# Column sums and copies of the transposed norm on ScalarE, key-weight split behind the second unit's decoding, in a two-layer cross-attention kernel

## Chip, cores and metric

One core of a Trainium2 chip. The metric is the device time of one execution of the whole kernel in microseconds (us), the median over runs. Engines: TensorE (PE, its weight loads PEld), VectorE (DVE), ScalarE (ACT), GpSimd (POOL), SyncE (SP, which issues all DMAs here).

## The reference, cut to what matters

Two layers on x (2 x 256 tokens, width 512) with a context ctx (2 x 512 tokens, width 512); each sublayer is x = x + f(layernorm(x)).

```python
# layer 0, first sublayer: a product of quantised matrices
q1, q2 = fake_quant(layernorm(x)), fake_quant(ctx)      # clip(round(x / s + z), 0, 255), then (q - z) * s
x = x + matmul(q1, q2)
# layer 0, second sublayer: a gated feed-forward with 4-bit weights, width 1792
g, u = layernorm(x) @ Wg.T, layernorm(x) @ Wu.T         # Wg = NF4_CODE[codes] * absmax, in blocks of 64
x = x + (silu(g) * u) @ Wd.T
# layer 1: cross-attention on ctx and x, 32 heads, 8 key heads; then 4 shared and 16 routed experts
k, v = kv @ Wk, kv @ Wv                                 # kv = context and own tokens; k is rms-normed
```

## The kernel before

Everything runs on one core with semaphores between hand-ordered engine programs; each engine's instructions run in the order in which its program lists them. Products of layer 1 are made in two f16 parts of each factor ("hi" from ScalarE, the rest "lo" from VectorE), with three matmuls for each product.

The stretch that matters is the first layer. While the inputs load, the context and the value weights are cast and split, and x is normed and quantised. TensorE then transposes the quantised x, makes the first context tile's values (`project_ctx_values(z)`: 24 matmuls into two PSUM banks), the row sums, and for both batches b the **column sums** of the quantised context (bank 4 + b, line 791) and the quantised product (line 799). VectorE corrects the product with both sums (lines 1249 to 1266): line 1255 reads the column sums out of PSUM into `xn[:, b]`, scaled by `qp[:, 2:3]`, and lines 1264 and 1266 add it to each token tile and to x. TensorE meanwhile makes the values of context tiles 1 and 2; tile 2 uses banks 4 and 5, and so waits for `colsum_read`. Then VectorE norms x again (`layernorm()`, its last line is 1156), and TensorE transposes the norm into banks 0 to 3 (`transpose_ln`, line 741). The **copies of the transposed norm** into `xnT32` are shared: ScalarE copies tiles k = 0 and 2 (line 577, counted by `ln_hi`) and VectorE k = 1 and 3 (line 1318, counted by `ln_ready`). TensorE makes context tile 3's values in other banks, and waits for both counts ahead of tile 4, which uses banks 0 and 1.

The feed-forward's 1792 columns are 14 units. A unit u has three weight blocks of 128 x 512, decoded from codes by six ScalarE curves (`curves`, line 504) and six VectorE terms (`combine_term`, line 1187, each in two halves). TensorE's order for a pair of units (`pair`, line 835): gate and up product of the even unit (`gate_up`, line 809, 16 matmuls), a context job, down product (`down`, line 816), gate and up product of the odd unit, a context job, down product. The context jobs of pair 0 are the values of context tiles 6 and 7; from pair 1 on they are the keys of context tile i - 1 (`project_keys`, which needs both parts of the key weights) and their transposes (line 829). `gate_up(u)` waits until VectorE has combined all terms of unit u; `down(u)` waits for `h_ready`, VectorE's product of the activated gate and the up product (`activate`, line 1274).

VectorE's order for pair i (line 1292): the six terms of unit 2i + 1, with `activate(2i)` between them (for pair 0 behind the third term), and for pair 0 the low part of context tile 6 behind the fifth; then the six terms of unit 2i + 2 with `activate(2i + 1)` behind the fifth; then the low part of the keys, or of context tile 7. Ahead of pair 0 stands **the split of the key weights** (`split_weights(wk32, ...)`, line 1325: four instructions of line 1193, each waiting for one of ScalarE's four copies into `w_k[0]`). SyncE loads codes and absmax rows for later units as the buffers come free, on the counts of curves and of terms; the second layer's first weights are loaded when the last unit is combined.

ScalarE's order ahead of pair 0: the values' high part of context tile 0, the four key-weight copies (128 x 1024 each), the first two curves of unit 0, tile 1, a curve, tile 2, three curves, two copies of the transposed norm, tile 3, then unit 1's curves between tiles 4 and 5.

Of the kernel before, what the change touches and what calls it, by code (L numbers as in the profile page):

```python
# [18 lines left out]
TOK, D, NB = 512, 512, 2  # L19
CTX = 512  # L20
TT, KD = TOK // P, D // P
# [59 lines left out]
def bass_xattn_ffn_two_layers(nc, x, ctx, ctx_t, quant, codes, absmax, wk, wv, wq, wo, norms,  # L81
# [6 lines left out]
    with ctxs:  # L88
# [352 lines left out]
        def _(act):  # L441
# [97 lines left out]
            def ctx_values_hi(z):  # L539
                values_hi(z, ctx_values(0, z), VALUE_BANKS[z])  # L540
# [25 lines left out]

            ctx_values_hi(0)
            act.wait_ge(wk_loaded, 16)
            for k in range(KD):
# [6 lines left out]
            curves(0, 0, range(3, NC))  # L576
            for k in range(0, KD, 2):
                act.wait_ge(ln_transposed, k + 1)
                copy(xnT32[:, k, :], LN_BANK0[k], 1.0, ln_hi)
# [150 lines left out]
        def _(pe):  # L730
# [135 lines left out]
            project_ctx_values(3, 2)  # L866
            pe.wait_ge(ln_hi, 2)
            pe.wait_ge(ln_ready, 2)
            project_ctx_values(4, 0)
# [11 lines left out]
            def normed(k):  # L881
                pe.wait_ge(ln_hi, 2 + k + 1)
                pe.wait_ge(ln_ready, 2 + k + 1)

# [176 lines left out]
            def expert_in(e, c):  # L1061
                pe.wait_ge(ew_hi, e + 1)
                pe.wait_ge(ew_split, e + 1)

                wait_past(pe, e_h_ready, e - 1)
                for j, done in ((0, e_gate_done), (1, e_up_done)):

                    def input_split(k):

                        if isinstance(e, int) and e == 0 and j == 0:  # L1070
                            pe.wait_ge(ln_hi, 2 + KD + k + 1)
                            pe.wait_ge(ln_ready, 2 + KD + k + 1)

                    product(bank[4 + 2 * (c % 2) + j], lambda a, k: e_w[c][a][:, k * 2 * P + j * P:k * 2 * P + (j + 1) * P],
                            lambda b, k: xnT[b][:, k, :], range(KD), done, wait_for=input_split)
# [27 lines left out]
        def _(dve):  # L1103
            step = Steps(dve, dve_step)
            vec = nc.vector
# [147 lines left out]
            for b in range(NB):  # L1253
                dve.wait_ge(colsum_done, b + 1)
                vec.tensor_scalar(xn[:, b, :], bank[4 + b], qp[:, 2:3], None, ALU.mult).then_inc(colsum_read, 1)
                for t in range(2 * b, 2 * b + 2):
# [35 lines left out]
            def pair(i, last=False):  # L1292
                with_keys = not isinstance(i, int) or i > 0
                for d in range(TERMS):
                    combine_term(i, 1, d)
                    if d == (4 if with_keys else 2):
                        activate(2 * i, 0)
                    if d == 4 and not with_keys:
                        ctx_values_lo(6)
                norm = key_rms(i - 1) if with_keys else iter(())  # L1300
                for d in range(TERMS):
# [13 lines left out]
            combine_term(0, 0, 0)  # L1315
            for k in range(1, KD, 2):
                dve.wait_ge(ln_transposed, k + 1)
                vec.tensor_copy(xnT32[:, k, :], LN_BANK0[k]).then_inc(ln_ready, 1)
            combine_term(0, 0, 1)
# [4 lines left out]
            ctx_values_lo(5)  # L1324
            split_weights(wk32, w_k, wk_hi, wk_split)
            dve.wait_ge(norms_loaded, 16)
# [23 lines left out]
            def ln_lo(done, banks):  # L1350
                for k in range(KD):
                    dve.wait_ge(ln_hi, done + k + 1)
                    vec.tensor_tensor(xnT[1][:, k, :], banks[k], xnT[0][:, k, :], ALU.subtract).then_inc(ln_ready, 1)

            ln_lo(2, LN_BANK1)
            run(key_rms(CT - 1, 1))
# [159 lines left out]
            run(back)  # L1516
            ln_lo(2 + KD, LN_BANK2)
            expert_lo(1, 1)
# [139 lines left out]
```

## Time and profile before

| what | value |
|---|---|
| median of 3 runs | 964.33 us (963.97 to 965.97) |
| the profiled execution | 961.18 us |
| its span | 959.0 us |
| TensorE busy | 887.4 us, 93% |
| VectorE busy | 764.8 us, 80% |
| ScalarE busy | 636.8 us, 66% |
| GpSimd busy | 220.2 us, 23% |

The rows come from one profiled execution; its own time is the span and what lies around it. Times in the trace count from the span's start. Matmuls overlap their neighbours, so the start of the next row tells when TensorE was free. A bracket at a row's end is the idle time of that engine before it, and what ended it.

### The profile page before, as it was taken

The page shows a single profiled execution, that of the slowest core. Times are in us where ns is not written, and L with a number is a line of the kernel's source. Part 1 is how long each engine was busy: PE and PEld are TensorE (multiplying, and loading weights), DVE is VectorE, ACT ScalarE, POOL GpSimd, SP SyncE. Part 2 cuts the span into 40 slices and gives each one's busy share as a digit, 9 for nine tenths or more (in the row PEclk, how much of TensorE's full clock was granted, in tenths as well). Part 3 has the DMA queues.
Part 4 walks back from the last instruction along what each step waited for, and adds up shares of the span by engine and source line. Part 5 has one row for each costly group of instructions (what it writes and reads, how often), then busy time and mean ns, then how long its engine had stood idle before and what let it go on. Part 6 is the DMA issues. An engine that isn't in the chain of part 4 may idle for free.

```text
span 959.0 us, 14228 instructions
## 1 busy us (share of the span) xinstructions
PE 887.4 (93%) x4248; PEld 422.0 (44%) x4248; DVE 764.8 (80%) x1366; ACT 636.8 (66%) x936; POOL 220.2 (23%) x147
## 2 busy tenths in 40 slices
PE   2898999999999878999999999999999879999998
PEld 1443444444454434444544444454544334444443
DVE  7999999999585567888788788878778876777776
ACT  6766989897276578777787777877777815333331
POOL 0000000000000035545445454454545500000000
PEclk9999999999999979999999999999999998999999
DMA  8532343342110039886877677678669762233301
GB/s 328 172 94 84 114 132 101 101 126 66 44 66 1 0 76 188 137 165 140 175 156 157 126 166 157 127 162 162 127 131 184 150 180 66 99 100 113 111 4 44
DMA packets 222212, 115.86 MB, mean 121 GB/s; under 512 B 203232, under 2 KB 203232, under 8 KB 222176
## 3 DMA queue, kind: packets, MB, share of 16 engines
q1 hardware_dynamic: 222176, 115.41, 51.0%
q8 instruction: 19, 0.31, 0.1%
q14 instruction: 17, 0.14, 0.0%
HBM read 64.01 MB, written 1.05 MB: 68 GB/s over the span
## 4 chain that ended last, share of the span: by engine, by line
issue 58%; POOL 21%; PE 17%; DVE 2%; ACT 1%; DMA 1%; POOLq 0%; SPq 0%; DVEq 0%; ACTq 0%
POOL arena L437 21%; PE psum L751 17%; ACT arena L443 1%; DMA arena<-wo 1%; DVE arena L1434 0%; DVE arena L1525 0%; POOLq L436 0%; DVE arena L1156 0%; SPq L372 0%; ACT arena L684 0%; DVE arena L1367 0%; DVE row_max L1407 0%; DVE bn L1139 0%; DVE arena L1426 0%; DVE arena L1534 0%
## 5 line engine op out<-in xcount | busy, mean ns | idle before, releaser
L751 PE MATMUL psum<-arena 128*128 128x512 f16 x2640 | 601.2, 381 | 31.9 <-DVE arena L1361 8.9
L751 PEld LDWEIGHTS psum<-arena 128*128 128x128 f16 (+1 forms) x2640 | 254.8, 98 | 345.3 <-issue 48.5
L437 POOL TENSOR_TENSOR arena<-arena 128x768 f16<-128x768 f32 x128 | 218.7, 1709 | 549.3 <-ACT arena L443 549.3
L443 ACT ACTIVATE arena<-arena 128x768 f16<-128x768 f32 (+2 forms) x220 | 193.4, 898 | 100.7 <-DVE arena L1531 72.5
L684 ACT ACTIVATE arena<-psum,neg_max,rq_now 128x768 f32<-128x768 f32 x128 | 126.9, 991 | 83.0 <-DVE neg_max L1416 81.4
L1407 DVE TENSOR_REDUCE row_max<-psum 128x1 f32<-128x768 f32 x128 | 122.1, 954 | 50.4 <-PE psum L976 49.5
L1187 DVE SCALAR_TENSOR_TENSOR arena<-arena 128x768 f32<-128x768 f32 x168 | 148.4, 952 | 2.3 <-ACT arena L504 2.2
L975 PE MATMUL psum<-arena 128*128 (+1 forms) x384 | 133.4, 383 | 1.3 <-ACT arena L684 1.1
L504 ACT ACTIVATE arena<-arena,curve_b 128x1536 f32<-128x1536 int32 (+1 forms) x84 | 127.8, 1566 | 5.2 <-DVE arena L1187 4.4
L443 ACT ACTIVATE arena<-psum 128x512 f16<-128x512 f32 (+3 forms) x126 | 72.6, 585 | 73.6 <-PE psum L751 62.5
L976 PE MATMUL psum<-arena 128*128 (+1 forms) x384 | 105.5, 275 | 0.0
L809 PE MATMUL psum<-arena 128*128 128x512 f32 x224 | 98.5, 593 | 2.6 <-DVE arena L1187 2.6
L1434 DVE SCALAR_TENSOR_TENSOR arena<-psum,inv_sum,arena 128x512 f32<-128x512 f32 x128 | 95.4, 745 | 4.6 <-PE psum L751 2.6
L809 PEld LDWEIGHTS psum<-arena 128*128 128x128 f32 x224 | 42.5, 190 | 56.2 <-issue 51.9
L1439 DVE SCALAR_TENSOR_TENSOR arena<-arena 128x1536 f16<-128x1536 f32 x20 | 35.1, 1757 | 35.2 <-ACT arena L443 35.2
L975 PEld LDWEIGHTS psum<-arena 128*128 (+1 forms) x384 | 37.6, 98 | 45.6 <-ACT arena L684 3.5
L1525 DVE SCALAR_TENSOR_TENSOR arena<-psum,combine,arena 128x512 f32<-128x512 f32 x80 | 54.3, 744 | 0.0
L816 PE MATMUL psum<-arena 128*128 128x512 f32 x112 | 51.0, 598 | 1.3 <-DVE arena L1274 1.3
L976 PEld LDWEIGHTS psum<-arena 128*128 (+1 forms) x384 | 37.7, 98 | 14.2
L1416 DVE TENSOR_SCALAR neg_max<-row_max,rq_now 128x1 f32<-128x1 f32 x128 | 27.4, 214 | 6.4 <-DVE rq_v L1382 1.2
L1367 DVE SCALAR_TENSOR_TENSOR arena<-arena 128x1024 f16<-128x1024 f32 x16 | 20.2, 1260 | 15.1 <-ACT arena L443 15.1
L816 PEld LDWEIGHTS psum<-arena 128*128 128x128 f32 x112 | 20.7, 190 | 24.3 <-issue 20.1
(125 smaller groups left out, 550.5 us busy)
## 6 DMA issues: line engine op xcount, KB each, us to landing
arena<-experts SPq DMA_DIRECT2D x20, 768.0 KB, 4.4
arena<-codes SPq DMA_DIRECT2D x14, 768.0 KB, 6.1
arena<-absmax SPq DMA_DIRECT2D x28, 384.0 KB, 5.0
arena<-wq SPq DMA_DIRECT2D x8, 1024.0 KB, 6.2
arena<-wo SPq DMA_DIRECT2D x16, 512.0 KB, 4.5
arena<-ctx_t SPq DMA_DIRECT2D x2, 1024.0 KB, 10.7
arena<-wv SPq DMA_DIRECT2D x2, 1024.0 KB, 12.8
arena<-ctx SPq DMA_DIRECT2D x2, 1024.0 KB, 15.0
```

The source lines that it names most:

```text
L437: pool.tensor_tensor(lo, probs[n % 2], hi, ALU.subtract).then_inc(probs_split, 1)
L443: nc.scalar.activation(o, i, ACT.Copy, scale=scale).then_inc(done, 1)
L504: nc.scalar.activation(target[name], source[name], ACT.Abs if name == "bend" else ACT.Square, scale=CURVES[name][0], bias=curve_b[:, f:f + ...
L684: nc.scalar.activation(probs[n % 2], SCORE[n % 2], ACT.Exp, scale=rq_now[:, h * TT + s:h * TT + s + 1], bias=neg_max[:, n % 4:n % 4 + 1], ...
L751: m = nc.tensor.matmul(o, lhs(a, k), rhs(b, k), start=first and n == 0, stop=last and n == total - 1)
L809: m = nc.tensor.matmul(o, w0[b][:, c + k * P:c + (k + 1) * P], xnT32[:, k, :], start=k == 0, stop=k == KD - 1)
L816: m = nc.tensor.matmul(DOWN[t], h0[b][:, t * P:(t + 1) * P], w0[b][:, 2 * D:3 * D], start=first, stop=True, skip_group_check=True)
L975: nc.tensor.matmul(o[:, 0:CTX], q, key_head(KTc[kb], g, b * CTX, CTX), start=p == 0, stop=p == parts - 1)
L976: m = nc.tensor.matmul(o[:, CTX:KEYS], q, key_head(KTl[kb], g, b * (KEYS - CTX), KEYS - CTX), start=p == 0, stop=p == parts - 1)
L1187: vec.scalar_tensor_tensor(o[:, r], in0[:, r], scalar, in1[:, r], op0, op1).then_inc(terms_combined, 1)
L1407: return step.did(vec.tensor_reduce(row_max[:, c], SCORE[n % 2], AX, ALU.max))
L1434: vec.scalar_tensor_tensor(x_res[:, s, :], PROJ[h % 2], inv_sum[:, c:c + 1], x_res[:, s, :], ALU.mult, ALU.add)\
```

## The change

ScalarE reads the column sums out of PSUM, right behind the high part of context tile 0 and ahead of the key-weight copies, and makes all four copies of the transposed norm. VectorE loses both. Its split of the key weights moves from ahead of pair 0 to the middle of pair 0, between the last term of unit 1 and the first term of unit 2. The counts of `ln_hi` and `ln_ready` in the later waits are adapted. No DMA and no matmul is changed.

```diff
@@ ScalarE
             ctx_values_hi(0)
+            for b in range(NB):
+                act.wait_ge(colsum_done, b + 1)
+                copy(xn[:, b, :], bank[4 + b], qp[:, 2:3], colsum_read)
             act.wait_ge(wk_loaded, 16)
...
-            for k in range(0, KD, 2):
+            for k in range(KD):
                 act.wait_ge(ln_transposed, k + 1)
                 copy(xnT32[:, k, :], LN_BANK0[k], 1.0, ln_hi)
@@ TensorE
             project_ctx_values(3, 2)
-            pe.wait_ge(ln_hi, 2)
-            pe.wait_ge(ln_ready, 2)
+            pe.wait_ge(ln_hi, KD)
             project_ctx_values(4, 0)
@@ VectorE
             for b in range(NB):
-                dve.wait_ge(colsum_done, b + 1)
-                vec.tensor_scalar(xn[:, b, :], bank[4 + b], qp[:, 2:3], None, ALU.mult).then_inc(colsum_read, 1)
                 for t in range(2 * b, 2 * b + 2):
                     dve.wait_ge(qprod_done, t + 1)
                     dve.wait_ge(colsum_read, b + 1)
@@ VectorE, pair(i)
                     if d == 4 and not with_keys:
                         ctx_values_lo(6)
+                if not with_keys:
+                    split_weights(wk32, w_k, wk_hi, wk_split)
                 norm = key_rms(i - 1) if with_keys else iter(())
...
             combine_term(0, 0, 0)
-            for k in range(1, KD, 2):
-                dve.wait_ge(ln_transposed, k + 1)
-                vec.tensor_copy(xnT32[:, k, :], LN_BANK0[k]).then_inc(ln_ready, 1)
             combine_term(0, 0, 1)
...
             ctx_values_lo(5)
-            split_weights(wk32, w_k, wk_hi, wk_split)
```

## Rows read from the trace of the kernel before

**Rows 1.** Page, parts 1 and 2: busy times, and granted clock in 40 slices

```profile
PE 887.4 (93%) x4248; PEld 422.0 (44%) x4248; DVE 764.8 (80%) x1366; ACT 636.8 (66%) x936; POOL 220.2 (23%) x147
...
PEclk9999999999999979999999999999999998999999
```

**Rows 2.** Timeline of TensorE: start, duration, line, operation, tile, count [idle before]

```profile
31.05 1.03 PE L791 MATMUL psum<-arena 128*128 128x512 bf16 x4
...
33.64 10.52 PE L751 MATMUL psum<-arena 128*128 128x512 f16 x48
45.72 1.97 PE L741 MATMUL psum<-ident,arena 128*128 128x128 f32 x16 [1.56 <-DVE arena L1156]
47.53 15.70 PE L751 MATMUL psum<-arena 128*128 128x512 f16 x72
63.07 7.03 PE L809 MATMUL psum<-arena 128*128 128x512 f32 x16
69.94 5.34 PE L751 MATMUL psum<-arena 128*128 128x512 f16 x24
75.53 3.67 PE L816 MATMUL psum<-arena 128*128 128x512 f32 x8 [0.25 <-DVE arena L1274]
81.84 7.13 PE L809 MATMUL psum<-arena 128*128 128x512 f32 x16 [2.65 <-DVE arena L1187]
...
94.00 3.60 PE L816 MATMUL psum<-arena 128*128 128x512 f32 x8
...
121.16 3.70 PE L816 MATMUL psum<-arena 128*128 128x512 f32 x8 [0.35 <-DVE arena L1274]
...
148.06 3.70 PE L816 MATMUL psum<-arena 128*128 128x512 f32 x8
```

**Rows 3.** Timeline of VectorE, same stretch

```profile
31.55 0.75 DVE L1255 TENSOR_SCALAR arena<-psum,qp 128x512 f32<-128x512 f32 x1
32.42 0.75 DVE L1264 SCALAR_TENSOR_TENSOR arena<-psum,row_term,arena 128x512 f32<-128x512 f32 x1
...
43.75 1.92 DVE L1156 TENSOR_SCALAR arena<-arena,mv,ln_r 128x512 f32<-128x512 f32 x4
...
49.71 1.28 DVE L1318 COPY arena<-psum 128x512 f32<-128x512 f32 x2
...
64.51 4.62 DVE L1193 SCALAR_TENSOR_TENSOR arena<-arena 128x1024 f16<-128x1024 f32 x4
...
79.97 10.51 DVE L1187 SCALAR_TENSOR_TENSOR arena<-arena 128x768 f32<-128x768 f32 x12
90.39 0.69 DVE L1274 SCALAR_TENSOR_TENSOR arena<-psum,arena 128x512 f32<-128x512 f32 x1
...
97.75 8.78 DVE L1187 SCALAR_TENSOR_TENSOR arena<-arena 128x768 f32<-128x768 f32 x10 [2.23 <-ACT arena L504]
...
123.01 1.41 DVE L1289 SCALAR_TENSOR_TENSOR arena<-psum,w_qk,arena 128x512 f16<-128x512 f32 x2 [0.17 <-ACT arena L536]
```

**Rows 4.** Timeline of ScalarE, the same

```profile
28.95 3.90 ACT L443 ACTIVATE arena<-arena 128x1024 f16<-128x1024 f32 x4
...
44.20 0.60 ACT L443 ACTIVATE arena<-psum 128x512 f16<-128x512 f32 x1 [1.99 <-PE psum L751]
44.70 4.64 ACT L504 ACTIVATE arena<-arena,curve_b 128x1536 f32<-128x1536 int32 x3
49.24 1.68 ACT L443 ACTIVATE arena<-psum 128x512 f32<-128x512 f32 x3
...
63.77 4.50 ACT L504 ACTIVATE arena<-arena,curve_b 128x1536 f32<-128x1536 int32 x3
```

**Rows 5.** Waits of ScalarE from 34 to 45: total, times, longest

```profile
ACT arena L443 <- PE psum L751: 5.2, 4, 2.0
```

**Rows 6.** Windows from 336 to 344: busy of each engine, then TensorE's granted clock

```profile
336.00:340.00 4.00, 2.64 (x16) 1.38 (x17) 1.57 (x3) 2.94 (x3) 0.00 (x0) 0.50 0.00 0
340.00:344.00 4.00, 3.30 (x11) 1.13 (x10) 3.94 (x6) 1.93 (x3) 0.93 (x1) 0.50 0.02 4
```

More of the change, by code:

```diff
@@ L881, in normed @@
             def normed(k):
-                pe.wait_ge(ln_hi, 2 + k + 1)
-                pe.wait_ge(ln_ready, 2 + k + 1)
+                pe.wait_ge(ln_hi, KD + k + 1)
+                pe.wait_ge(ln_ready, k + 1)
             def project_queries(h, o, ks=range(KD), wait_for=lambda k: None):
@@ L1070, in input_split @@
                         if isinstance(e, int) and e == 0 and j == 0:
-                            pe.wait_ge(ln_hi, 2 + KD + k + 1)
-                            pe.wait_ge(ln_ready, 2 + KD + k + 1)
+                            pe.wait_ge(ln_hi, 2 * KD + k + 1)
+                            pe.wait_ge(ln_ready, KD + k + 1)
                     product(bank[4 + 2 * (c % 2) + j], lambda a, k: e_w[c][a][:, k * 2 * P + j * P:k * 2 * P + (j + 1) * P],
@@ L1351, in ln_lo @@
                 for k in range(KD):
-                    dve.wait_ge(ln_hi, done + k + 1)
+                    dve.wait_ge(ln_hi, KD + done + k + 1)
                     vec.tensor_tensor(xnT[1][:, k, :], banks[k], xnT[0][:, k, :], ALU.subtract).then_inc(ln_ready, 1)
-            ln_lo(2, LN_BANK1)
+            ln_lo(0, LN_BANK1)
             run(key_rms(CT - 1, 1))
@@ L1516, in _ @@
             run(back)
-            ln_lo(2 + KD, LN_BANK2)
+            ln_lo(KD, LN_BANK2)
             expert_lo(1, 1)
```

## The prediction

> **What bounds the kernel now.** I read the page first: TensorE is busy for 93% of the span [rows 1], so only TensorE's waits can be won. The change touches the first 100 us, so I then read each engine's own timeline there and looked for stretches in which TensorE's next row doesn't follow its last one. After the 48 value matmuls that start at 33.64 it waits 1.56 us for the layer norm's last write, before the transposes at 45.72; after the down projection of unit 0 (75.53) it waits 2.65 us for VectorE's decoding of unit 1 and starts the gate product at 81.84; and it waits 0.25 and 0.35 us for an h from VectorE at 75.53 and 121.16 [rows 2]. From 94.00 on it runs back to back but for 0.35 us in every second pair of units, where h comes late from VectorE: 121.16 shows it, three pairs do it, and the one after it, at 148.06, doesn't [rows 2]. So until about 90 us VectorE sets the pace, and after that TensorE does, with VectorE a few tenths behind. What TensorE gains by 94.00 should stay to the end, as everything later starts from semaphores.
>
> **Part 1: the column sums.** VectorE has two tensor_scalars of 0.75 us in the chain of the layer norm's input, the first from 31.55 to the next row at 32.42 [rows 3]. ScalarE makes them now. Its price isn't in the trace for a scale held in a tile; the nearest rows are its PSUM-to-SBUF copies, three in 1.68 us, 0.56 each [rows 4]. The first sum's matmuls are over well before 31.55, the second's at 31.05 + 1.03 = 32.08 [rows 2], so the sums are read by about 30.1 and 32.7; VectorE wants them at 31.6 and, four instructions of 0.75 later, at 34.5. The chain shortens by 32.42 - 31.55 = 0.87 and by about 0.8: 1.65 us. The last normed tile moves from 43.75 + 1.92 = 45.67 [rows 3] to 44.0. TensorE is free at 45.72 - 1.56 = 44.16 [rows 2], so all 1.56 us of its wait go, and no more: what is late next is TensorE's own work.
>
> What queues behind the new wait: ScalarE's queue is in order, so its four key-weight copies (3.90 us from 28.95 [rows 4]) start at about 32.75, and the first curves and the value copies with them, 3.8 us late. Nobody wants the key weights before the keys' product, behind the gate product of unit 2. In the value copies from 34 to 45 ScalarE waits four times for TensorE, 5.2 us in all [rows 5], 1.99 of it right before 44.20 [rows 4], so it is on time again there. The curves of unit 0 that VectorE wants first, 2.4 us behind the norm's last tile at 44.0, are ready near 42.3. Cost nothing, with 1.4 us of cover; without it every us late would be one on the copies of part 2.
>
> **Part 2: the transposed norm.** Now ScalarE copies tiles 0 and 2 from 49.24, behind three curves (44.70, 4.64 us), and VectorE tiles 1 and 3 in 1.28 us from 49.71 [rows 3, 4]. After: four by ScalarE at 0.55 each, 49.24 to about 51.45, for its start is set by the curves, which hang on the value copy at 44.20 and don't move. The transposes start at 44.16, the third value tile at 47.53 - 1.56 = 45.97, and its 24 matmuls end 5.2 us later (72 in 15.70 [rows 2]), at 51.2. The fourth tile needs banks 0 and 1 and waits for all four copies, until 51.5, where it stood at 47.53 + 5.2 = 52.75. So of 1.56 us some 0.3 is given back: **1.25 us** remain at the gate product of unit 0 (63.07 goes to 61.8). VectorE meanwhile runs out of work: it saves 1.65 + 1.28 us but waits for ScalarE's third value tile (read now after four copies, near 52.1), and is about 0.9 us early for the rest of unit 0, 60.3 instead of 61.2; it isn't needed before 61.8.
>
> Here a rule speaks against the change. The row of the very copy that is moved says 0.56 us on ScalarE against 0.64 on VectorE [rows 3, 4]. The Trainium skill, "ScalarE: Activation LUTs", section Rules for kernel authors, says to use VectorE for multiplications and adds, being up to about three times as fast in bf16. By that factor the fourth tile would wait until far behind its present start; here both sides are fp32 out of PSUM, the trace has the other order, and the sum goes by the trace.
>
> **Part 3: the moved split.** Four instructions, 4.62 us from 64.51 [rows 3], leave the place ahead of unit 1's decoding and go behind it. No DMA moves with them. VectorE reaches 64.51 - 1.25 = 63.25. The small weights after the split take it to 63.7; unit 1's first term waits for ScalarE's bend curve (the first of the three at 63.77 [rows 4], now 62.5 to 64.05). From 64.1: three terms of two halves at 0.876 us (twelve in 10.51 [rows 3]) to 69.4; unit 0's h (0.69) to 70.05; two terms to 73.55; the seventh value tile's low part, whose second half waits for TensorE (69.94 - 1.2 + 5.3 = 74.05) and ScalarE, to 75.35; the last term to 77.1. TensorE: gate product 61.8, value tile 68.7, down projection 73.9, no wait (the 0.25 is gone), and free at 77.35. The gate product of unit 1 starts there instead of at 81.84: 4.5 us early, its 2.65 wait gone.
>
> The split then runs from 77.1 to 81.6. Unit 2's first term started at 79.97 + 1.75 = 81.72 [rows 3], so it starts **0.1 us earlier than now**: on this chain part 3 is neutral. Its five terms take 8.75 us, and unit 1's h follows at 90.3 (90.39 now), ready at 90.95. TensorE is through with the eighth value tile at 77.35 + 6.9 + 5.2 = 89.4 and waits **1.6 us** for that h; the down projection starts at 91.0 instead of 94.00 [rows 2]. So **3.0 us** at this point: the 4.5 are cut by the new wait.
>
> **After it.** Unit 2 is decoded at 92.7, before TensorE asks at 94.4. VectorE's waits around the eighth value tile (2.23 us for a curve before unit 3 at 97.75 [rows 3], 1.4 before that) go, as the curves come 4.4 us earlier with TensorE's tile; it gains 3.8 us over its old time and stays ahead of TensorE for one pair. So the 0.35 wait at 121.16 goes: h of unit 3 waits only for TensorE's up product (about 117.0), is ready at 117.65, and TensorE is through with the key transposes at 121.16 - 0.35 - 3.0 = 117.8 [rows 2]. That is **0.35 more: 3.35 us**. The key's low part (123.01, where VectorE waits for ScalarE and so for TensorE [rows 3]) puts VectorE back to 3.0 early, so the next pair waits 0.35 where it didn't (148.06), and the one after doesn't where it did: 3.0 and 3.35 in turn. The last odd pair leaves 3.35. The weights' loads of the second layer hang on the last decoding and come earlier with it.
>
> **Sum:** 3.3 us off. The span goes from 959.0 to 955.7, the profiled execution from 961.18 to 957.9. That execution lies 3.15 us under the median of the runs shown (964.33); taken from the median, the forecast is 961.0. About 0.2% (1.9 us) is what a measurement of this kernel can tell from no change, so 962.4 divides faster from same.
>
> **Bounds of the unknown costs.** The column-sum copy with its scale in a tile: from 0.56 (row of the copy) to 0.75 (VectorE's row); both fit before VectorE asks. The fourth value tile's wait: none to 0.6 us (if the curves end late), worth nothing at unit 1's down projection, as the h there is VectorE's. Unit 1's h: VectorE's chain from 64.1 has nothing in it but rows that I know, plus the wait at 74.05; if that wait is 0.5 us longer, so is everything after. A gain above 3.35 needs that chain to run faster, through 64.1: up to 0.4 us. Hence 3.7 to 2.5 off, 960.6 to 961.8.
>
> **The rivals.**
> - *A, as worked out:* 961.0, chance 0.67.
> - *B, the split eats the gain.* It now stands ahead of unit 2's decoding, in a place where VectorE has no idle time. If unit 2's first terms slip, through a curve or a code load late behind them, TensorE's wait of 1.6 us at the eighth tile grows one for one; when h comes at 93 or later, only the front's 1.25 us stay: 963.1. For it: VectorE has only 0.1 us in hand against now. Against it: all those curves start earlier or when they did. Chance 0.16.
> - *C, the change doesn't do what it says.* ScalarE, blocked by the column sums, is still late at 44.20, the curves and the four copies end near 52.8, where the fourth tile starts now, and the front gives nothing back; VectorE's chain is late with them: 964.3. The point is a delay of more than 5.2 us, where I count 3.8. Chance 0.06.
> - *D, slower through the clock.* TensorE's granted clock is 0.50 from 336 on, that is 1.2 GHz, after a stretch in which it had only short matmuls and waits; in those 8 us it is busy 2.64 + 3.30 us [rows 6], at the upper level half of that, so one such drop costs 3.0 us. The kernel has other places of thin work in attention, and all of them are shifted by 3.3 us. One drop more leaves 964.0 (no change), two more make 967.0, slower; it takes two. For it: a drop is there. Against: of the 40 slices of the span one reads 7 and one 8, all others 9 [rows 1]. Chance 0.07 for one more, 0.04 for two. The Trainium skill, "TensorE: Matmul & The Clock Gate", section What's actually happening, says that the activity monitor runs free of the kernel's start. By that rule a shifted kernel can meet a drop elsewhere; no row here shows it, one profile can't.
>
> **How the numbers follow.** Faster by over 0.2%: A, less a tenth or so for a median of few runs (those shown span 2.0 us) that lands above 962.4, plus some of B: 0.71. Same: the rest of A and B, C, one drop: 0.24. Slower: two drops and what I don't see: 0.05. The range leaves out the tails: from 959.3 (A's best bound and half the runs' scatter) to 963.6 (B and most of its scatter).
>
> **What would show it.** In the profile of the changed kernel: ScalarE's two column-sum copies near 29.5 and 32.1, its key-weight copies from about 32.8, and a value copy still at 44.2. TensorE's transposes at 44.2 with no wait. The fourth value tile after a wait of some 0.3 us, gate product at 61.8. Gate product of unit 1 near 77.4 with almost no wait; VectorE's split at 77.1; a new wait of 1.6 us before the down projection at 91.0; 0.35 us waits in the other pairs than now (near 145 and 199); the layer norm after the first layer 3.3 us early; the granted clock low near 333, and near 790 to 810 as now. I am wrong if the down projection of unit 1 starts later than 92, if the copies end behind 52.5, or if the 3.3 us are there at 260 and gone at 400.

## The result, and the profile after

The changed kernel takes 959.11 us (median of five, 955.71 to 959.48), the kernel before 963.97 in the same series (five, 962.80 to 965.97). The ratio is 0.994, with a 95% interval from 0.9921 to 0.9958: faster by 4.9 us, where 3.3 were forecast, and 0.2 us below the range's lower end of 959.3. The profiled execution took 959.48, its span is 957.3 (959.0 before).

The page, parts 1 and 2, answers to [rows 1]:

```profile
PE 889.2 (93%) x4248; PEld 422.9 (44%) x4248; DVE 760.6 (79%) x1362; ACT 638.7 (67%) x940; POOL 219.8 (23%) x147
...
PEclk9999999999999979999999999999999999999999
```

TensorE's busy time is 1.8 us higher, though the clock's row has one low slice less (the 8 in the 34th place is gone); the section on the size comes back to that. TensorE's timeline (start, duration, line, operation, tile, count, idle before), against [rows 2]; lines 744, 754, 812 and 819 are 741, 751, 809 and 816 of before:

```profile
44.21 1.97 PE L744 MATMUL psum<-ident,arena 128*128 128x128 f32 x16
46.02 5.34 PE L754 MATMUL psum<-arena 128*128 128x512 f16 x24
51.54 10.53 PE L754 MATMUL psum<-arena 128*128 128x512 f16 x48 [0.18 <-ACT arena L443]
61.91 7.03 PE L812 MATMUL psum<-arena 128*128 128x512 f32 x16
...
73.96 3.60 PE L819 MATMUL psum<-arena 128*128 128x512 f32 x8
77.39 7.03 PE L812 MATMUL psum<-arena 128*128 128x512 f32 x16
...
91.09 3.70 PE L819 MATMUL psum<-arena 128*128 128x512 f32 x8 [1.49 <-DVE arena L1274]
...
117.99 3.70 PE L819 MATMUL psum<-arena 128*128 128x512 f32 x8
...
145.04 3.70 PE L819 MATMUL psum<-arena 128*128 128x512 f32 x8
```

The 1.56 us before the transposes are gone (44.21, where it was 45.72). The fourth value tile waits 0.18 us. The gate product of unit 0 is 1.16 us early (61.91), that of unit 1 4.45 us (77.39 for 81.84), and its wait of 2.65 us is gone. A new wait of 1.49 us stands before unit 1's down projection, which is 2.91 us early (91.09 for 94.00), and unit 3's, without its 0.35 us wait, 3.17 us (117.99 for 121.16). VectorE's timeline, against [rows 3]:

```profile
31.75 0.75 DVE L1264 SCALAR_TENSOR_TENSOR arena<-psum,row_term,arena 128x512 f32<-128x512 f32 x1
...
42.24 1.91 DVE L1158 TENSOR_SCALAR arena<-arena,mv,ln_r 128x512 f32<-128x512 f32 x4
...
52.00 1.29 DVE L1201 SCALAR_TENSOR_TENSOR arena<-psum,arena 128x512 f16<-128x512 f32 x2 [1.99 <-ACT arena L443]
...
64.20 5.30 DVE L1189 SCALAR_TENSOR_TENSOR arena<-arena 128x768 f32<-128x768 f32 x6 [0.34 <-ACT arena L504]
...
77.13 4.62 DVE L1195 SCALAR_TENSOR_TENSOR arena<-arena 128x1024 f16<-128x1024 f32 x4
81.67 8.77 DVE L1189 SCALAR_TENSOR_TENSOR arena<-arena 128x768 f32<-128x768 f32 x10
90.36 0.68 DVE L1274 SCALAR_TENSOR_TENSOR arena<-psum,arena 128x512 f32<-128x512 f32 x1
...
120.22 1.41 DVE L1289 SCALAR_TENSOR_TENSOR arena<-psum,w_qk,arena 128x512 f16<-128x512 f32 x2 [0.54 <-ACT arena L536]
```

The first row is the first add of the product; the column sums before it are gone. VectorE is 1.5 us early at the last norm (42.24 for 43.75), waits 1.99 us for ScalarE at 52.00 and 0.34 us for the bend curve at 64.20; the split (77.13) is followed by unit 2's first term at 81.67, where it began at 81.72 before. ScalarE's timeline, against [rows 4]:

```profile
29.73 0.69 ACT L443 ACTIVATE arena<-psum,qp 128x512 f32<-128x512 f32 x1 [0.67 <-PE psum L794]
32.32 0.69 ACT L443 ACTIVATE arena<-psum,qp 128x512 f32<-128x512 f32 x1 [1.90 <-PE psum L794]
32.90 3.88 ACT L443 ACTIVATE arena<-arena 128x1024 f16<-128x1024 f32 x4
...
44.40 0.60 ACT L443 ACTIVATE arena<-psum 128x512 f16<-128x512 f32 x1 [1.77 <-PE psum L754]
44.90 4.64 ACT L504 ACTIVATE arena<-arena,curve_b 128x1536 f32<-128x1536 int32 x3
49.45 3.01 ACT L443 ACTIVATE arena<-psum 128x512 f32<-128x512 f32 x6
...
62.60 4.50 ACT L504 ACTIVATE arena<-arena,curve_b 128x1536 f32<-128x1536 int32 x3
```

The two column sums take 0.69 us each, the second after a wait of 1.90 us that holds the key-weight copies back to 32.90; at 44.40 ScalarE waits for TensorE again, so it has caught up. The six copies from 49.45 are the four of the norm and two of the third value tile.

### The profile page after: what moved, and what is told of

It is laid out like the page before. It is cut to its first block, busy times and chain, and to the rows that moved or that the text cites. A ratio compares the mean times of both kernels' runs of the same rounds, so it can differ in the third digit from the quotient of the medians.

```text
span 957.3 us, 14226 instructions
## 1 busy us (share of the span) xinstructions
PE 889.2 (93%) x4248; PEld 422.9 (44%) x4248; DVE 760.6 (79%) x1362; ACT 638.7 (67%) x940; POOL 219.8 (23%) x147
## 3 DMA queue, kind: packets, MB, share of 16 engines
HBM read 64.01 MB, written 1.05 MB: 68 GB/s over the span
## 4 chain that ended last, share of the span: by engine, by line
issue 58%; POOL 21%; PE 17%; DVE 2%; ACT 1%; DMA 0%; POOLq 0%; SPq 0%; DVEq 0%; ACTq 0%
POOL arena L437 21%; PE psum L754 17%; ACT arena L443 1%; DMA arena<-wo 0%; DVE arena L1432 0%; DVE arena L1523 0%; POOLq L436 0%; DVE arena L1158 0%; SPq L372 0%; ACT arena L687 0%; DVE arena L1365 0%; DVE row_max L1405 0%; DVE bn L1141 0%; DVE arena L1424 0%; DVE arena L1532 0%
## 5 line engine op out<-in xcount | busy, mean ns | idle before, releaser
L812 PEld LDWEIGHTS psum<-arena 128*128 128x128 f32 x224 | 42.5, 190 | 53.3 <-issue 52.6
```

Of the source, the lines that this page charges most:

```text
L812: m = nc.tensor.matmul(o, w0[b][:, c + k * P:c + (k + 1) * P], xnT32[:, k, :], start=k == 0, stop=k == KD - 1)
```

## Experiments

The whole kernel's executions scatter by some 2 us, which is as much as the parts are worth, so for the parts the start of a row in the trace decides, and later kernels were cut behind the first layer.

**The parts alone.** `sums` has only the two column-sum copies on ScalarE, `copies` only the four copies of the norm, `split` only the moved split:

```diff
# sums: before, with (and VectorE's two reads taken out)
+            for b in range(NB):
+                act.wait_ge(colsum_done, b + 1)
+                copy(xn[:, b, :], bank[4 + b], qp[:, 2:3], colsum_read)
# copies: before, with (and the counts of ln_hi, ln_ready adapted)
-            for k in range(0, KD, 2):
+            for k in range(KD):
# split: before, with, in VectorE's pair(0) behind unit 1's terms (and the old call taken out)
+                if not with_keys:
+                    split_weights(wk32, w_k, wk_hi, wk_split)
```

> Only the column sums move to ScalarE; copies shared and split of the key weights as before. My working: transposes at 44.2, gate product of unit 0 near 61.5, all of VectorE's waits of TensorE shift with it, down projection of unit 1 near 92.5, first row of the second layer near 258.5: gain 1.5 us. Rival (the split's place decides alone): gate product of unit 0 early, but down projection of unit 1 at 94.0 and gain 0.

> Only the copies of the transposed norm all go to ScalarE. My working: TensorE's fourth value tile stays at 52.7, because it isn't ready earlier, and VectorE waits longer for the third tile's high part: gain 0 within 0.2 us at every later row. Rival (VectorE's 1.28 us less work carries on to the decoding of unit 1): gate product of unit 1 at 80.6 instead of 81.84, gain 1.3.

> Only the split of the key weights moves behind unit 1's decoding. My working: gate product of unit 0 stays at 63.07, that of unit 1 comes near 78.6, down projection of unit 1 near 92.3, and the 0.35 us wait of unit 3 goes: gain 2.1 us. Rival (the split eats what it gives, as it stands ahead of unit 2's decoding): down projection of unit 1 at 93.5 to 94, gain under 0.5.

Measured: sums 961.42 (12 executions), copies 962.65 (12), split 960.89 (12), the kernel before 963.26 in the same series (29). Their ratios reach from 0.9964 to 0.9998, 0.9977 to 1.0011 and 0.9965 to 1.0001, so the times alone settle little. The rows do. TensorE's timeline in sums:

```profile
44.05 1.97 PE L744 MATMUL psum<-ident,arena 128*128 128x128 f32 x16
...
61.39 7.03 PE L812 MATMUL psum<-arena 128*128 128x512 f32 x16
...
80.16 7.13 PE L812 MATMUL psum<-arena 128*128 128x512 f32 x16 [2.64 <-DVE arena L1190]
...
92.31 3.60 PE L819 MATMUL psum<-arena 128*128 128x512 f32 x8
```

in split:

```profile
63.13 7.03 PE L809 MATMUL psum<-arena 128*128 128x512 f32 x16
...
78.61 7.03 PE L809 MATMUL psum<-arena 128*128 128x512 f32 x16
...
92.32 3.70 PE L816 MATMUL psum<-arena 128*128 128x512 f32 x8 [1.50 <-DVE arena L1274]
```

and in copies:

```profile
45.79 1.97 PE L741 MATMUL psum<-ident,arena 128*128 128x128 f32 x16 [1.55 <-DVE arena L1155]
...
63.14 7.03 PE L809 MATMUL psum<-arena 128*128 128x512 f32 x16
...
81.91 7.13 PE L809 MATMUL psum<-arena 128*128 128x512 f32 x16 [2.64 <-DVE arena L1186]
```

Sums: unit 1's down projection at 92.31, 1.7 us early, with the 2.64 us wait still in its place; the rival (the split's place decides alone) falls. Split: 92.32, 1.7 us early, and its 0.35 us wait at unit 3 is gone too, 1.9 in all; the rival falls. Copies: every row is where it was before, within 0.07 us of offset. Alone, part 2 is worth nothing, as worked out.

**The changed kernel again**, three more series, for the size.

> The changed kernel, unaltered. At TensorE's start of the first-layer value tiles of the second layer (256.79) it is 3.2 us ahead of the kernel before, and 1.4 to 1.7 us more can come or go with how often the granted clock drops in attention. Theory 1 (the extra over 3.3 us is chance, from where the clock drops fall in each execution): median gain 2.5 to 4.5 us, and the profile's start of that row is again 256.8 within 0.1. Theory 2 (the change also makes attention or the experts faster): gain 4.5 us or more again, with the same clock as before.

> The changed kernel unaltered once more. So far its fastest executions but one lie at 957.55 to 957.86 and those of the kernel before at 960.85 to 961.5: 3.3 us apart, while the medians are 4.9 to 5.0 apart. Theory 1 (the change shifts every execution by 3.3 us, and the rest is how many executions meet more clock drops in attention, by chance): over more runs the median gain comes down to 2.5 to 4.3, fastest to fastest stays at 3.3. Theory 2 (the changed kernel also meets fewer drops): median gain 4.6 us or more for the third time.

> The changed kernel a fourth time, for the size. Theory 1 (3.2 us and scatter): median gain anywhere from 2.2 to 4.6. Theory 2 (fewer drops in attention as well): 4.6 or more.

Medians: 958.24 against 963.26 (6 and 29 executions), 961.09 against 964.07 (11 and 28), 961.27 against 964.61 (6 and 13): 5.0, 3.0 and 3.3 us. The first is theory 2's, the next two are theory 1's. The differences of the means in the four series are 5.7, 4.8, 2.9 and 3.5 us; weighted by their own scatter they give 3.9, with a standard error of 0.3. But the four lie further apart than that scatter allows, and an error that covers it is 0.6. So the whole kernels can't tell 3.2 from 4, and the theories had to be divided in a shorter kernel.

**Later by a constant.** Does attention depend on when it starts?

```diff
+            sp.wait_ge(warmed, 8)                       # SyncE, ahead of its first DMA
             sp.dma_start(x_res, ...)
...
+            for i in range(8):                          # ScalarE, instead of one
+                wait_past(act, warmed, i)
+                nc.scalar.activation(warm[:, :], ones[:, :], ACT.Silu).then_inc(warmed, 1)
```

> The changed kernel, with the first load held back until ScalarE has made eight one-column instructions, so that all later work starts some 2 to 4 us later. Theory 1: the second layer starts that much later and the whole is slower than the changed kernel by just that much, in the fastest executions and in the median. Theory 2 (drops depend on the time since the launch, and the earlier attention meets fewer): its median is more than the delay plus 1 us above the changed kernel's, as drops come back to what they are before.

The transposes start at 47.24, 3.0 us later than in the changed kernel, and the median is 963.73 against 961.09 of again2 in the same series: 2.6 us. The delay comes through and nothing on top, so the launch's distance isn't what matters.

**The first layer alone.** All behind the first layer's feed-forward is left out in these kernels (the keys of the last two context tiles, attention and experts); they store the first layer's result. `first_before` and `first_before2` are the kernel before, `first_after` the changed one.

> The kernel before with everything behind the first layer's feed-forward left out (the keys of the last two context tiles, attention and the experts), and the first layer's result stored. No attention, so no clock drops of attention. About 266 us, with a scatter well under 0.5 us. Its use is the comparison with the next one.

> The changed kernel cut the same way. Both theories want it 3.2 us faster than first_before, since the traces are that far apart at this row; what differs is what they say of the rest. If it is 3.2 within 0.2 here, all that the whole kernels show beyond it (4.9, 5.0 and 3.0 us in three comparisons) comes from attention and the experts, whose instructions are the same, and Theory 1 calls it the scatter of those. If it is 4 us or more here, my sum for the first layer is what was too small.

The changed one: 265.53 to 265.86, five executions. The kernel before: 268.93, 268.99 and 269.07, and then 270.38 and 270.70. That is some 3 us above the 266 that was expected of it. The low group's mean is 3.3 us above the changed kernel's (3.2 by the traces), and there is a second group another 1.5 us up, where a scatter under 0.5 was expected. The profile caught one of those. TensorE's timeline, and its windows (busy times of the engines, then TensorE's granted clock):

```profile
81.96 8.78 PE L816 MATMUL psum<-arena 128*128 128x512 f32 x16 [2.64 <-DVE arena L1195]
```

```profile
78.00:82.00 4.00, 1.36 (x5) 0.29 (x3) 4.00 (x7) 3.96 (x3) 0.00 (x0) 0.99 0.00 0
82.00:84.00 2.00, 2.00 (x3) 0.97 (x4) 2.00 (x3) 0.32 (x2) 0.00 (x0) 0.50 0.33 55
84.00:86.00 2.00, 2.00 (x5) 0.83 (x4) 2.00 (x3) 1.90 (x2) 0.00 (x0) 0.67 1.06 273
86.00:90.00 4.00, 4.00 (x11) 1.76 (x10) 4.00 (x6) 1.59 (x2) 0.00 (x0) 1.00 0.72 229
```

Right behind the wait of 2.64 us the granted clock is 0.50, the level of 1.2 GHz, from about 82 to 85, and the same 16 matmuls that took 7.13 us [rows 2] take 8.78, which is 1.65 us. Nothing in the execution of [rows 2] shows it, as it was of the other kind. That gave a third theory, that the wait which the change removes lets the clock drop in some executions; four more cut kernels test it.

```diff
# first_fill: the kernel before, cut, with
                 down(2 * i, 0)
+                if first:
+                    for k in range(8):
+                        nc.tensor.matmul(GATE, ctxT[0][:, k % KD, 0:P], w_v[0][:, k % KD, 0:512], start=True, stop=True)
                 gate_up(2 * i + 1, 1)
# first_sums, first_split: sums and split, cut
```

> The kernel before, cut behind the first layer, a second time. In the first series three executions took 268.9 to 269.1 us and two 270.4 and 270.7; the profiled one of these shows the granted clock at 0.50 from about 82 to 85, right behind TensorE's wait of 2.64 us. Theory 3 (that wait lets the clock drop in some executions, at 1.6 us each, and the change removes wait and drop): two groups again, 269.0 and 270.5. Theory 1 (the two were chance of another kind): all near 269, or groups at other distances.

> Cut, with the column sums on ScalarE alone: the wait of 2.64 us before unit 1's gate product stays. Theory 3: most executions at 267.4 and some at 269.0. Theory 1: all at 267.4.

> Cut, with the split moved alone: the wait of 2.64 us is gone, one of 1.5 us stands before unit 1's down projection. Theory 3: all executions at 266.9 within 0.3, none 1.5 us higher. Theory 1: the same share of high ones as in the kernel before.

> The kernel before, cut, with eight matmuls of 128x512 into the free gate bank behind unit 0's down projection; their result is overwritten by the gate product. They fill 1.7 us of the 2.64 us wait and take away no time from the chain. Theory 3: all executions at 269.0, none at 270.5. Theory 1: some at 270.5 as before.

| cut kernel | TensorE's wait before unit 1's gate product | executions, us |
|---|---|---|
| first_before | 2.64 | 268.93, 268.99, 269.07, 270.38, 270.70 |
| first_before2 | 2.64 | 269.01, 269.14, 270.54, 270.54, 270.62 |
| first_sums | 2.64 | 267.51, 268.95, 268.97, 269.08, 270.54 |
| first_fill | 0.92 | 269.01, 269.05, 269.08, 269.10, 269.27 |
| first_split | none | 266.98, 267.04, 267.19, 267.20, 267.27 |
| first_after | none | 265.53, 265.58, 265.84, 265.85, 265.86 |

TensorE's timeline in first_fill, and in first_split:

```profile
79.16 1.89 PE L862 MATMUL psum<-arena 128*128 128x512 f16 x8
81.97 7.13 PE L816 MATMUL psum<-arena 128*128 128x512 f32 x16 [0.92 <-DVE arena L1198]
```

```profile
78.78 7.03 PE L816 MATMUL psum<-arena 128*128 128x512 f32 x16
```

The same gate product in first_before2 (the profiled execution took 269.01), and in first_sums (269.08):

```profile
81.86 7.13 PE L816 MATMUL psum<-arena 128*128 128x512 f32 x16 [2.64 <-DVE arena L1195]
```

```profile
80.26 8.83 PE L819 MATMUL psum<-arena 128*128 128x512 f32 x16 [2.64 <-DVE arena L1198]
```

So an execution of the low group has the full clock behind the wait, and the second profile with a drop has it at the same place (granted clock 0.50 from 82 to 84). first_fill starts the gate product at 81.97 as the kernel before does (81.96), takes away no work and adds eight matmuls; it only fills the wait, and the long executions are gone; if one in two were long as before, five short ones would be luck of 1 in 32. Wherever the 2.64 us wait stands, there are long ones, 5 of 10 in the kernel before and 4 of 5 in first_sums; wherever it is filled or gone, none in 15. Theory 3 holds in the cut kernels. The groups lie 1.53 us apart (means 269.03 and 270.56), so at one in two the wait cost 0.76 us on the mean beside what the rows show; ten executions allow a share from a fifth to four fifths, and so 0.3 to 1.2 us. The mean of the cut kernel before is 269.79 and of the changed 265.73: **4.06 us**, beside 3.9 with an error of 0.6 for the whole. In first_sums most executions were expected at 267.4 and some at 269.0; it was one and three, and one stands at +3.0, which would be two drops; no profile shows where the second one is.

That the drop is as frequent in whole kernels isn't shown. Three profiles of whole kernels have the wait, those of the kernel before, of sums and of copies, and in all three the gate product behind it takes 7.13 us, at the full clock; at one in two that is luck of 1 in 8.

**A wait that moves.** `halves` puts two of the four splits behind context tile 7, to free unit 1's h:

```diff
-                    split_weights(wk32, w_k, wk_hi, wk_split)
+                    split_weights(wk32, w_k, wk_hi, wk_split, range(2))
...
                     ctx_values_lo(7)
+                    split_weights(wk32, w_k, wk_hi, wk_split, range(2, KD))
```

> The changed kernel with two of the four splits of the key weights put still later, behind the low part of context tile 7. Unit 1's h is 2.3 us earlier, so TensorE's wait of 1.49 us before the down projection at 91.09 goes: it starts at 89.6. My theory (VectorE's total work up to unit 3 is what bounds TensorE here, so a wait only moves): the wait comes back before the down projection of unit 3, at 117.8 to 118.0, and the whole gains under 0.5 us over the changed kernel. Rival (the wait at 91 is a matter of order only): down projection of unit 3 at 116.5 and 1.5 us gained to the end.

```profile
89.53 3.60 PE L819 MATMUL psum<-arena 128*128 128x512 f32 x8
...
117.76 3.70 PE L819 MATMUL psum<-arena 128*128 128x512 f32 x8 [1.41 <-DVE arena L1274]
```

The down projection of unit 1 comes at 89.53 with no wait, and that of unit 3 waits 1.41 us until 117.76: the wait has moved by a pair, as expected. The whole took 958.85 (5 executions; ratio to before 0.994, 0.9922 to 0.9958), which is 2.2 us under again2 of the same series, where under 0.5 was expected. The cut kernels below give 0.6 us for the same edit, so a median of five whole executions can be off by more than 1 us.

`halves_shared` also gives VectorE its two copies of the norm back.

> Column sums by ScalarE, two of the four splits behind unit 1 and two behind context tile 7, and the copies of the transposed norm shared again by ScalarE and VectorE. With the copies shared the fourth value tile doesn't wait (0.18 us in the changed kernel), so the gate product of unit 0 starts near 61.6; from unit 3 on VectorE's work bounds as in the halves run: second layer 0.3 to 0.6 us ahead of the changed kernel. Rival (VectorE's 1.28 us of copies land on the chain to unit 3's h): down projection of unit 3 behind 118.5 and slower than the changed kernel.

959.89 (8 executions; ratio 0.9954, 0.9937 to 0.997). Its gate product of unit 0 starts at 61.57 and unit 3's down projection at 116.94, and its second layer's first load at 276.22 where the changed kernel's is at 277.27: 1.05 us, more than the 0.3 to 0.6 expected. Both were cut to measure that:

> The halves kernel, cut behind the first layer. Its whole had its second layer's first load 0.2 us ahead of the changed kernel's. Theory (VectorE's work bounds, the wait only moves): 265.84 less 0.3, 265.5 within 0.2, and no execution 1.5 us higher, as no wait of TensorE is over 1.5 us.

> The halves_shared kernel, cut. Its whole had its second layer's first load 1.05 us ahead of the changed kernel's (276.22 against 277.27): 264.8 within 0.2. The rival, that the 1.05 us were of that execution alone: 265.5.

265.26 (265.14 to 265.35) and 264.56 (264.45 to 264.65), each 0.2 us below what was expected, beside 265.84 of the changed kernel. So the halves are worth 0.6 us and sharing the copies 0.7 more: the gate product of unit 0 comes at 61.44 instead of 61.76, and the wait before unit 3's down projection is 1.03 us instead of 1.38. So VectorE's total work isn't the only bound, as VectorE has 1.28 us more to do there. It does it in time that it idles otherwise: its wait for ScalarE before 51.85 is 1.99 us in first_halves, and 0.21 us before 51.91 in first_halves_shared, where ScalarE has two copies less ahead of the third value tile. The best version found is 1.3 us ahead of the changed kernel in the first layer; in whole kernels that is below what these series can tell.

**The split on GpSimd.** It is idle here, so its time seems free:

```diff
+            pool.wait_ge(ln_transposed, KD)
+            for k in range(KD):
+                pool.wait_ge(wk_hi, k + 1)
+                n = step.did(pool.tensor_scalar(wk32[:, k, :], wk32[:, k, :], WSCALE, None, ALU.mult))
+                step.wait(n)
+                pool.tensor_tensor(w_k[1][:, k, :], wk32[:, k, :], w_k[0][:, k, :], ALU.subtract).then_inc(wk_split, 1)
```

> The changed kernel with the split of the key weights made by GpSimd (a multiplication in place and a subtraction for each of the four parts, behind the transposes at 46), so VectorE has 4.62 us less work before unit 2. My theory (VectorE's total work bounds TensorE up to unit 3): down projection of unit 1 at 89.6 and of unit 3 at 116.5, second layer 1.5 to 2 us earlier than in the changed kernel. Rival (GpSimd's use of the memory ports slows VectorE's fp32 instructions beside it): unit 0's terms take over 0.9 us each instead of 0.88, the gate product of unit 0 comes behind 61.9, and the gain is under 1 us or a loss.

965.57 (12 executions), against 964.07 before: a ratio of 1.0013 (0.9999 to 1.0028), and 4.5 us over the changed kernel of the same series. Groups of instructions from 52 to 62 (count, busy, mean ns of one), here:

```profile
L1196 DVE SCALAR_TENSOR_TENSOR arena<-arena 128x768 f32<-128x768 f32 x8 | 13.7, 1774 | 0.0
...
L436 POOL TENSOR_SCALAR arena<-arena 128x1024 f32<-128x1024 f32 x2 | 6.9, 3471 | 0.0
L438 POOL TENSOR_TENSOR arena<-arena 128x1024 f16<-128x1024 f32 x2 | 4.9, 2458 | 0.2
...
L1208 DVE SCALAR_TENSOR_TENSOR arena<-psum,arena 128x512 f16<-128x512 f32 x2 | 1.3, 676 | 0.0
```

and in the changed kernel, the same stretch:

```profile
L1189 DVE SCALAR_TENSOR_TENSOR arena<-arena 128x768 f32<-128x768 f32 x8 | 7.0, 950 | 0.0
...
L1201 DVE SCALAR_TENSOR_TENSOR arena<-psum,arena 128x512 f16<-128x512 f32 x5 | 3.2, 681 | 2.0 <-ACT arena L443 2.0
```

and what TensorE makes of it:

```profile
66.28 8.83 PE L819 MATMUL psum<-arena 128*128 128x512 f32 x16 [4.32 <-DVE arena L1196]
...
83.57 7.03 PE L819 MATMUL psum<-arena 128*128 128x512 f32 x16
```

VectorE's terms, with two inputs from SBUF, take 1.77 us on the mean beside GpSimd instead of 0.95; its instructions that read one input from PSUM stay at 0.68. TensorE waits 4.32 us for unit 0 (66.28), and a clock drop follows (granted clock 0.50 from 68 to 70, 8.83 us for 16 matmuls). The rival was right, and by far more than it said. The Trainium skill, "SBUF — State Buffer", section SBUF: two separate sides, says that VectorE with two SBUF inputs and GpSimd take a shared pair of ports in turn, each for a whole instruction. The trace agrees for the PSUM readers, which are untouched, and for GpSimd's subtraction, which has two inputs: the term that starts at 49.67 lasts 2.88 us, and the subtraction under way since 49.02 ends at 51.73. It doesn't agree for the multiplication, with one input: beside the one from 46.16 to 48.93 a first term takes 1.66 us, and those from 47.93 and 48.80 take 0.94 as without GpSimd.

## Why the prediction was wrong in size

The forecast direction and its chain of rows up to unit 1's down projection held; the size was short, and the time fell just outside the range.

| step | forecast | measured |
|---|---|---|
| transposes, no wait | 44.16 | 44.21 |
| fourth value tile, wait | 51.5, 0.3 | 51.54, 0.18 |
| gate product of unit 0 | 61.8 | 61.91 |
| gate product of unit 1 | 77.35 | 77.39 |
| split; unit 2's first term | 77.1; 81.6 | 77.13; 81.67 |
| down projection of unit 1, wait | 91.0, 1.6 | 91.09, 1.49 |
| down projection of unit 3 | 117.8 | 117.99 |
| first layer, executions without a drop | 3.3 | 3.3 |
| first layer, mean over executions | 3.3 | 4.06 |
| whole kernel, median | 961.0 | 959.11 |

**Part 1** was right: 1.56 us of wait gone, ScalarE on time again at 44.4, its copy 0.69 us, between the bounds of 0.56 and 0.75. It is worth 1.5 us alone (267.51, the one execution of first_sums at that level, against 269.03, both without a drop).

**Part 2** was right for what it does alone (nothing) and mis-sized beside the others: "some 0.3 is given back" was 0.18 at the fourth tile. VectorE's wait for ScalarE's third value tile was in the working ("near 52.1"; it ends at 52.00 after 1.99 us), but was taken to cost nothing, as VectorE "isn't needed before 61.8". Measured together with the halved split the moved copies cost 0.7 us, a part at unit 0's gate product and the rest in the chain of the h's. No run tells whether it costs as much with the split whole.

**Part 3** was right in its rows, within 0.1 us, and here stands the failed step: "its 2.65 wait gone" was priced as time in which TensorE waits and no more. The term was to be larger by what the wait does to the clock behind it: in the cut kernels 1.53 us in one execution of two, 0.76 on the mean. I used the profile of one execution, in which the clock is full there, as if all were like it, and the forecast's rival D gave the clock only the other sign: that a shifted kernel may meet more drops. The evidence against it ("one reads 7 and one 8, all others 9") was one execution's, too.

**After it**: the 0.35 us of unit 3 went, as forecast. The alternation came with less, and not by waits in the other pairs as forecast (0.35 us near 145 and 199): two waits of some 0.2 us stand at 172.18 and 226.35, in the pairs that waited 0.37 and 0.36 before, and the lead is 3.17 us at 117.99, 3.02 at 145.04 and 3.18 at 172.18. At the second layer the whole is 3.2 us early and not 3.3.

**The sum and the range.** Of the 1.9 us between 961.0 and 959.11, 0.8 would be the clock behind the wait, by the count in the cut kernels; 0.4 is the kernel before, whose median came to 963.97 after two more executions where I took 964.33; the other 0.8 has no cause that a run shows, and scatter can hold it, as the interval of the ratio is 1.8 us wide to each side and the later series came out at 5.0, 3.0 and 3.3. That the time fell outside by 0.2 us is in part luck: the changed kernel's later medians are 958.24, 961.09 and 961.27, two of them in the middle of the range. The bounds took "up to 0.4 us" as the most that the chain could give beyond 3.3. With the clock's term in it the forecast would have been 960.2, and a range of the same width around it would have held the time.

Rivals: B fell (the wait at 91.09 is 1.49, not more) and C fell (ScalarE on time). D is not settled. In the profiled executions attention does take back most of the lead. SyncE's timeline has the second layer's loads of query weights, the second and third of them before and then after:

```profile
355.23 0.90 SPq L360 DMA_DIRECT2D arena<-wq  x1
...
404.79 1.04 SPq L360 DMA_DIRECT2D arena<-wq  x1
```

```profile
352.02 0.90 SPq L360 DMA_DIRECT2D arena<-wq  x1
...
404.48 1.02 SPq L360 DMA_DIRECT2D arena<-wq  x1
```

The first loads start at 280.48 and 277.27. So the lead is 3.2 us at 277 and 0.3 at 404, and that is a sign which the prediction itself named for being wrong, "there at 260 and gone at 400". The instructions between the last two loads are the same in all whole kernels; that stretch took 49.6 us in the profile of before and 49.6, 49.9 and 51.5 in those of split, sums and copies, but 52.5 to 54.6 in four of the changed kernel, 53.1 in late, and 51.2, 53.3 and 53.0 in halves, halves_shared and pool_split. Behind the low stretch of the granted clock at 336 to 346, which all have there or a few us earlier, the changed kernel's profile has two short drops more, at 358 and 388, which the page's row of 40 slices hides. One or two such drops are in all eight profiles of kernels with the sums and the split moved, one in that of copies, and none in the other three. That is what D said of a shifted kernel.

Against D stand the timed executions. If attention took back 3 us, the whole kernel couldn't be 3.9 us faster where the first layer alone is 4.06; the difference is 0.2, with an error of some 0.7, and 3 us are outside it. The profiled executions also aren't typical: those of the changed kernel were the slowest of their series in three of four, and that of the kernel before, 961.18, lies under all five timed ones (962.80 to 965.97). TensorE's busy time, 889.2 us against 887.4, fits the added drops. What stays open is how much attention takes or gives on the mean, within about 1 us, and why the drops beyond 345 show in one group of profiles and hardly in the other.

## What to carry to other kernels

A wait of TensorE may cost more than its length: look at the granted clock behind it, and count executions, since one profile shows only one side of a coin. When whole-kernel scatter is as large as the effect, cut the kernel behind the stretch in question and time that; five executions within 0.3 us showed here what 28 whole ones could not. When an engine is behind for several units, moving its work to a later place moves most of the wait with it (1.49 us at unit 1 became 1.41 at unit 3, for 0.6 us won). Put work where that engine is idle: two copies given back to VectorE, which waited there, won 0.7 us. An idle engine isn't free when it slows the busy one, as GpSimd did.

## What the runs showed of the hardware

- After a wait of 2.64 us, which followed a wait of 0.24 and 3.6 us of work, the granted clock fell to 0.50 for some 3 us in two of three profiled executions of cut kernels (first_before and first_sums, not first_before2), and 5 of 10 executions of the kernel before, cut, were 1.53 us longer; with eight matmuls in the wait (0.92 us of it left) none of five was. Three profiles of whole kernels with the wait show no drop there. The Trainium skill, "TensorE: Matmul & The Clock Gate", section What's actually happening, says that the activity monitor runs free of the kernel; two kinds of execution of one kernel agree with that.
- VectorE's fp32 instruction with two SBUF inputs took 1.77 us on the mean beside GpSimd's fp32 instructions and 0.95 without, one with an input from PSUM 0.68 in both. Single ones took 2.88 us beside GpSimd's subtraction of two inputs, and 0.94 or up to 1.8 beside its multiplication with one.
- ScalarE's copy of 128x512 out of PSUM took 0.60 us with a constant scale and 0.69 with a scale held in a tile.
